# Aggregating a quad of edges on TensorE: 42-column and 126-column products tile by tile, behind one wait

## The chip, the cores and the metric

The kernel runs on one core of one Trainium2 chip. The metric is the device time of one execution in microseconds (us); smaller is better. Engines are named as in the profile: PE is TensorE's matmul, PEld its weight load, DVE is VectorE, ACT is ScalarE, POOL is GpSimd, SP is SyncE.

## The reference

One message-passing layer on a graph of 3125 nodes and 53125 edges, sorted by destination. A node has 32 scalars and 32 vectors of three (128 features); an edge has four attributes and ten basis lengths.

```python
h = relu(layernorm(x))
s0, s1 = fctp(h, node_vec1, W_sc0, W_sc1)          # the node's own path
y0, y1 = fctp(h, node_vec1, W_l10, W_l11)          # what neighbours read
w = silu(lengths @ W_fc1 / sqrt(10)) @ W_fc2 / sqrt(100)   # four weights of 32 per edge
w1, w2, w3, w4 = split(w)
x0s, x1s = y0[src], y1[src]                        # a gather by edge
mid0a = w1 * x0s * ea0
mid0b = w4 * einsum('eum,em->eu', x1s, ea1) / sqrt(3)
mid1a = (w2 * x0s)[:, :, None] * ea1[:, None, :]
mid1b = w3[:, :, None] * x1s * ea0[:, None, :]
agg = segment_sum(concat(mid0a, mid0b, mid1a, mid1b), dst) / 4
z0, z1 = fctp(agg, node_vec1, W_l20, W_l21)
out = x + sin(pi/8) * s + cos(pi/8) * z
```

## The kernel before

Edges are handled in **quads** of 512 (four tiles of 128 edges); there are 104 quads, eight to a turn of the loop (j = 0 to 7), 13 turns. Ahead of the loop a prologue normalises the nodes, writes the table of y to memory and fills the first buffers.

For each quad five engines do their part, each in its own written order, tied by semaphores:

- **POOL** gathers the rows of y by edge from memory into `y_src`, four indirect DMAs a quad (L341, 400 in the loop, for quads 4 to 103). It runs ahead by up to seven quads: it waits for the indices, which ACT copies (`idx_now`, L362) once DVE has read an earlier quad's rows (`y_free`, L676).
- **PE** makes the edge weights in two steps (`fc1`, L765, two passes of 512 columns; `fc2`, L770, eight passes of 128 columns, for the next quad), and then the **aggregation** of the quad: products times a 0/1 selection of the destination, scaled by the edge attributes. Four matmuls of 42 columns (`prod[..., 0, :]` by the ea0 part, L821) go to columns 0 to 41 of a PSUM bank, four of 126 columns (`prod[..., 1, :]` by the three ea1 parts, L825) to columns 42 to 167. Each matmul in f32 is two passes with a weight load each, so either run is eight passes in the trace ("the 42-run" and "the 126-run" below). After two quads of each turn (j = 2 and 5) comes a `linear` (L799 and L804, eight passes), which maps finished nodes to the output.
- **ACT** applies SiLU between fc1 and fc2 (L414).
- **DVE** multiplies weights by gathered rows: L665 and L668, after which `prod_a_done` tells that `prod[..., 0, :]` is complete, then L671, after which `prod_b_done` tells the same of `prod[..., 1, :]`. It then adds the bank of the quad before to the sums in SBUF (L601) and builds the selection of the next quad (`sel`, L559).

PE's order in an iteration of the loop is fc2 (next quad), fc1 (the one after), 42-run, 126-run, linear where there is one. Nothing but the order in the code and the semaphores decides it.

Of the kernel before, what the change touches and what calls it, by code (L numbers as in the profile page):

```python
# [42 lines left out]
TQ = 4  # L43
# [59 lines left out]
def edge_conv_program(nc, x, consts, fc1_w, src_idx, dst_tiles, dst_quads,  # L103
# [7 lines left out]
    with ctx:  # L111
# [6 lines left out]
        def sem(name):  # L118
            return ctx.enter_context(nc.semaphore(name))
# [102 lines left out]
        prod_b_done = sem("prod_b_done")  # L222
# [474 lines left out]
        def _(pe):  # L697
# [31 lines left out]
            for g in range(len(GROUPS)):  # L729
                transposes(g)  # L730
                if g:
# [8 lines left out]
                             start=True, stop=True).then_inc(s_win, 1)  # L740
# [23 lines left out]
            def fc1(col, group, i):  # L764
                nc.tensor.matmul(fc1_ps[i][0:HID, :], fc1_sb[:, group, :], len_sb[:, col],  # L765
                                 start=True, stop=True).then_inc(fc1_done, 1)

            def fc2(i):
                for t in range(TQ):
                    last = nc.tensor.matmul(w_ps[i][:, t * P:(t + 1) * P], h_sb[:, i, t * P:(t + 1) * P],  # L770
                                            fc2_sb[:, :], start=True, stop=True)
                last.then_inc(fc2_done, 1)
# [21 lines left out]
            def linear(half, n):  # L794

                pe.wait_ge(staged, n)
                pe.wait_ge(flushed, n)
                o = flush_ps[half][:, 0:P]
                nc.tensor.matmul(o, stage_sb[:, 0, half, :], w_sb[:, W_AGG:W_AGG + P], start=True, stop=False)  # L799
                for d in range(3):  # L800

                    cols = o.rearrange("p (k u) -> p k u", k=4)[:, 0:d + 2:d + 1, :]
                    wd = w_sb[:, W_DOT + 64 * d:W_DOT + 64 * (d + 1)].rearrange("p (k u) -> p k u", k=2)
                    last = nc.tensor.matmul(cols, stage_sb[:, 1 + d, half, :], wd, start=False, stop=(d == 2))  # L804
                last.then_inc(mapped, 1)

            pe.wait_ge(s_len, 16 * (len(LEN_CUTS) - 1))
            with nc.tensor.Fori(0, rounds) as r:
                with nc.tensor.Fori(0, TURNS) as b:
                    for j in range(BODY):  # L810
                        i = j % 2
                        step = r * QUADS + b * BODY + j

                        pe.wait_ge(silu_done, step + 2)
                        fc2((j + 1) % 2)
                        fc1(bass.ds((b + (j + 2) // BODY) * QE, QE), (j + 2) % BODY, i)

                        pe.wait_ge(sel_done, step + 1)
                        pe.wait_ge(prod_a_done, step + 1)
                        for t in range(TQ):  # L820
                            nc.tensor.matmul(agg_ps[i][:, 0:WIN], prod[:, i, t, 0, :], sel[:, i, t, 0, :],  # L821
                                             start=(t == 0), stop=(t == TQ - 1))
                        pe.wait_ge(prod_b_done, step + 1)
                        for t in range(TQ):
                            last = nc.tensor.matmul(agg_ps[i][:, WIN:NK * WIN], prod[:, i, t, 1, :],  # L825
                                                    sel[:, i, t, 1:NK, :].rearrange("p k n -> p (k n)"),
                                                    start=(t == 0), stop=(t == TQ - 1))
                        last.then_inc(agg_done, 1)
                        for k, at in enumerate(FLUSH_AT):
                            if j == at + 1:  # L830
                                linear(k, (r * TURNS + b) * 2 + k + 1)

            for _ in range(WARM_END):
                last = nc.tensor.matmul(w_ps[1][:, :], ones[:, :], h_t[:, 0:4, :].rearrange("p c f -> p (c f)"),
                                        start=True, stop=True)
# [84 lines left out]
```

## Time and profile before

| what | value |
|---|---|
| time, median of 3 runs | 552.61 us (551.49 to 560.17) |
| the profiled execution: span | 719.1 us |
| mean granted TensorE clock in it | 0.729 |
| PE busy | 599.2 us, 83% of the span |
| POOL busy | 408.6 us, 57% |
| DVE busy | 368.5 us, 51% |

The span runs from the first to the last instruction of the one profiled execution. That execution is 166.5 us longer than the median of the runs without a profile; a time of its own beside the span isn't listed, so its span is used. "Granted clock" is the share of full speed that TensorE's throttle let through: 1.00 is 2.4 GHz, 0.50 is 1.2 GHz. A PE shown busy need not be at its peak, since matmuls are pipelined and their ends are modelled.

### The profile page before, as it was taken

Reading aid. Unit: us, or ns where it says so; the run is one execution under the profiler, and the core shown is the slowest. Engines: PE = TensorE matmul, PEld = TensorE weight load, DVE = VectorE, ACT = ScalarE, POOL = GpSimd, SP = SyncE. Lnnn points to the kernel's source line nnn. Section 1 sums busy time; section 2 is a strip of 40 time slices with the busy share of each in tenths; the row PEclk is TensorE's granted clock in tenths of the full one; section 3 lists DMA queues with packets and bytes.
Section 4 is the critical chain, followed back from the end, with each engine's and each line's share of the span. In section 5 each row is a group of like instructions: output and inputs, shape, how many; then the busy total and the mean of one; then the engine's idle time right before and its main releaser. Section 6 shows DMA issues by size and latency. Waiting matters only on the chain.

```text
span 719.1 us, 10843 instructions
## 1 busy us (share of the span) xinstructions
PE 599.2 (83%) x3141; PEld 506.6 (70%) x3141; DVE 368.5 (51%) x1041; ACT 101.9 (14%) x286; POOL 408.6 (57%) x424
## 2 busy tenths in 40 slices
PE   7548979679979797967897786979797978899797
PEld 6537867567868586856786675868585867788686
DVE  6437456455436544545563455455464455445375
ACT  5443111001111011101111010111110111011010
POOL 7364566665556656656555656566666566555600
PEclk8777587685677667968577877587785588556799
DMA  8471111111111111111111111111111111111100
GB/s 226 123 193 31 31 51 40 44 51 36 40 51 38 42 44 44 44 51 40 40 47 40 44 41 43 47 44 39 49 44 40 47 40 44 44 40 40 51 4 15
DMA packets 25005, 37.08 MB, mean 52 GB/s; under 512 B 7213, under 2 KB 17581, under 8 KB 24757
## 3 DMA queue, kind: packets, MB, share of 16 engines
q0 software_dynamic: 13312, 27.30, 14.6%
q1 hardware_dynamic: 11685, 9.69, 5.0%
q8 instruction: 3, 0.05, 0.0%
q14 instruction: 5, 0.04, 0.0%
HBM read 33.49 MB, written 3.47 MB: 51 GB/s over the span
## 4 chain that ended last, share of the span: by engine, by line
PE 58%; another core or an unknown queue 30%; issue 5%; ACT 4%; DVE 1%; ACTq 0%; DVEq 0%
PE w_ps L770 17%; PE fc_ps L765 15%; PE agg_ps L825 11%; PE agg_ps L821 10%; ACT h_sb L414 2%; PE flush_ps L804 1%; PE win_ps L804 1%; ACT xn L374 1%; PE agg_ps L724 1%; ACT idx_now L362 1%; PE w_ps L724 1%; PE flush_ps L799 1%; PE fc_ps L713 0%; DVE agg L262 0%
## 5 line engine op out<-in xcount | busy, mean ns | idle before, releaser
L341 POOL DMA_INDIRECT y_src<-y_table,idx_now x400 | 388.0, 970 | 269.5 <-issue 135.5
L770 PE MATMUL w_ps<-c_sb,h_sb 100*128 100x128 f32 x840 | 160.6, 353 | 70.3 <-ACT h_sb L414 59.7
L821 PEld LDWEIGHTS agg_ps<-sel,prod 128*128 128x128 f32 x832 | 144.1, 242 | 85.7 <-issue 77.5
L770 PEld LDWEIGHTS w_ps<-c_sb,h_sb 100*128 100x128 f32 x840 | 145.7, 261 | 78.2 <-ACT h_sb L414 66.4
L825 PE MATMUL agg_ps<-sel,prod 128*128 128x126 f32 x832 | 162.2, 348 | 14.3 <-issue 14.1
L825 PEld LDWEIGHTS agg_ps<-sel,prod 128*128 128x128 f32 x832 | 139.1, 248 | 17.1 <-issue 17.1
L414 ACT ACTIVATE h_sb<-fc_ps 100x512 f32<-100x512 f32 x105 | 62.8, 598 | 578.4 <-PE fc_ps L765 328.7
L765 PE MATMUL fc_ps<-len_sb,fc_sb 80*100 (+1 forms) x212 | 144.3, 769 | 0.1
L821 PE MATMUL agg_ps<-sel,prod 128*128 128x42 f32 x832 | 135.3, 318 | 9.1 <-issue 9.0
L559 DVE SCALAR_TENSOR_TENSOR sel<-c_sb,dst_rel,ea_sb 128x168 f32<-128x168 f32 x420 | 137.3, 389 | 2.6 <-issue 0.2
L601 DVE TENSOR_TENSOR agg<-agg,agg_ps 128x168 f32 x105 | 34.2, 326 | 171.4 <-PE agg_ps L825 79.4
L665 DVE TENSOR_TENSOR prod<-w_ps,y_src 128x256 f32<-128x256 f32 x104 | 44.2, 425 | 99.9 <-remote 42.2
L671 DVE TENSOR_TENSOR prod<-w_ps,y_src 128x384 f32<-128x384 f32 x104 | 57.0, 548 | 0.0
L668 DVE TENSOR_TENSOR prod<-w_ps,y_src 128x384 f32<-128x384 f32 x104 | 57.0, 548 | 0.0
L765 PEld LDWEIGHTS fc_ps<-len_sb,fc_sb 80*100 80x100 f32 x212 | 40.0, 221 | 0.4 <-issue 0.4
L362 ACT COPY idx_now<-idx_sb 128x4 int32 (+1 forms) x107 | 19.7, 186 | 0.3 <-DVEq L676 0.3
L327 POOL DMA_INDIRECT y_src<-x_dram,idx_sb x16 | 15.3, 954 | 4.7 <-issue 4.7
L629 DVE SCALAR_TENSOR_TENSOR out_sb<-flush_ps,c_sb,out_sb 128x128 f32 x14 | 4.9, 350 | 25.2 <-remote 23.1
L804 PE MATMUL flush_ps<-c_sb,stage_sb 128*128 128x64 f32 x84 | 15.1, 335 | 0.0
L804 PEld LDWEIGHTS flush_ps<-c_sb,stage_sb 128*128 128x128 f32 x84 | 15.1, 262 | 0.0
L804 PE MATMUL win_ps<-c_sb,stage_sb 128*128 128x64 f32 x84 | 13.3, 305 | 0.0
L804 PEld LDWEIGHTS win_ps<-c_sb,stage_sb 128*128 128x128 f32 x84 | 13.1, 232 | 0.0
(90 smaller groups left out, 196.5 us busy)
## 6 DMA issues: line engine op xcount, KB each, us to landing
y_src<-y_table,idx_now POOLq DMA_INDIRECT x400
len_sb<-lengths_dram SPq DMA_DIRECT2D x3, 640.0 KB
out_dram<-out_sb SPq DMA_DIRECT2D x14, 128.0 KB
y_table<-xn SPq DMA_DIRECT2D x6, 256.0 KB
ea_sb<-edge_at_dram SPq DMA_DIRECT2D x1, 840.0 KB
out_sb<-x_dram SPq DMA_DIRECT2D x1, 832.0 KB
out_sb<-x_dram SPq DMA_DIRECT2D x1, 512.0 KB
c_sb<-consts_dram SPq DMA_DIRECT2D x1, 375.0 KB
```

The source lines that it names most:

```text
L341: pool.indirect_dma_start(y_src[:, slot, t, 0:FEAT], None, y_table[:, :], bass.IndirectOffsetOnAxis(idx_now[:, slot, t:t + 1], 0),).then_i ...
L414: nc.scalar.activation(h_sb[:, i, :], fc1_ps[i][0:HID, :], ACT.Silu, scale=C_FC1).then_inc(silu_done, 1)
L559: last = nc.vector.scalar_tensor_tensor(sel[:, i, t, :, :], iota.unsqueeze(1).to_broadcast([P, NK, WIN]), dst_rel[:, bass.ds(col + t, 1)], ...
L601: nc.vector.tensor_tensor(here, here, agg_ps[i][:, 0:NK * WIN].rearrange("p (k n) -> p k n", k=NK), ALU.add).then_inc(summed, 1)
L665: nc.vector.tensor_tensor(pr[:, :, :, 0, :], w[:, :, 0:2, :], y[:, :, 0:1, :].to_broadcast([P, TQ, 2, MUL]), ALU.mult)
L668: nc.vector.tensor_tensor(pr[:, :, 0, 1:4, :], w[:, :, 2:3, :].to_broadcast([P, TQ, 3, MUL]), y[:, :, 1:4, :], ALU.mult).then_inc(prod_a_d ...
L671: nc.vector.tensor_tensor(pr[:, :, 1, 1:4, :], w[:, :, 3:4, :].to_broadcast([P, TQ, 3, MUL]), y[:, :, 1:4, :], ALU.mult).then_inc(prod_b_d ...
L765: nc.tensor.matmul(fc1_ps[i][0:HID, :], fc1_sb[:, group, :], len_sb[:, col], start=True, stop=True).then_inc(fc1_done, 1)
L770: last = nc.tensor.matmul(w_ps[i][:, t * P:(t + 1) * P], h_sb[:, i, t * P:(t + 1) * P], fc2_sb[:, :], start=True, stop=True)
L804: last = nc.tensor.matmul(cols, stage_sb[:, 1 + d, half, :], wd, start=False, stop=(d == 2))
L821: nc.tensor.matmul(agg_ps[i][:, 0:WIN], prod[:, i, t, 0, :], sel[:, i, t, 0, :], start=(t == 0), stop=(t == TQ - 1))
L825: last = nc.tensor.matmul(agg_ps[i][:, WIN:NK * WIN], prod[:, i, t, 1, :], sel[:, i, t, 1:NK, :].rearrange("p k n -> p (k n)"), start=(t = ...
```

## The change

The 42-column and the 126-column matmul of one tile now stand next to each other, four tiles in turn, and PE waits for both sets of products ahead of the first. The accumulation flag `start` is set by the first 42-column matmul of a quad alone; the first 126-column one has `start=False`, and its columns lie in the same bank.

```diff
                         pe.wait_ge(sel_done, step + 1)
                         pe.wait_ge(prod_a_done, step + 1)
+                        pe.wait_ge(prod_b_done, step + 1)
                         for t in range(TQ):
                             nc.tensor.matmul(agg_ps[i][:, 0:WIN], prod[:, i, t, 0, :], sel[:, i, t, 0, :],
-                                             start=(t == 0), stop=(t == TQ - 1))
-                        pe.wait_ge(prod_b_done, step + 1)
-                        for t in range(TQ):
+                                             start=(t == 0), stop=(t == TQ - 1), skip_group_check=True)
                             last = nc.tensor.matmul(agg_ps[i][:, WIN:NK * WIN], prod[:, i, t, 1, :],
                                                     sel[:, i, t, 1:NK, :].rearrange("p k n -> p (k n)"),
-                                                    start=(t == 0), stop=(t == TQ - 1))
+                                                    start=False, stop=(t == TQ - 1), skip_group_check=True)
                         last.then_inc(agg_done, 1)
```

PE's rows for a plain quad (j = 1) before, from fc1 to the fc2 that follows; "waits" names the semaphores, `x3` three more of the same:

```order
L765 MATMUL fc_ps<-len_sb,fc_sb 100x512
L821 MATMUL agg_ps<-sel,prod 128x42 [waits prod_a_done,sel_done]
L821 MATMUL agg_ps<-sel,prod 128x42 x3
L825 MATMUL agg_ps<-sel,prod 128x126 [waits prod_b_done]
L825 MATMUL agg_ps<-sel,prod 128x126 x3
L814 REGISTER_ALU
L770 MATMUL w_ps<-c_sb,h_sb 128x128 [waits silu_done]
```

The same place in the changed kernel:

```order
L765 MATMUL fc_ps<-len_sb,fc_sb 100x512
L822 MATMUL agg_ps<-sel,prod 128x42 [waits prod_b_done,prod_a_done,sel_done]
L824 MATMUL agg_ps<-sel,prod 128x126
L822 MATMUL agg_ps<-sel,prod 128x42
L824 MATMUL agg_ps<-sel,prod 128x126
L822 MATMUL agg_ps<-sel,prod 128x42
L824 MATMUL agg_ps<-sel,prod 128x126
L822 MATMUL agg_ps<-sel,prod 128x42
L824 MATMUL agg_ps<-sel,prod 128x126
L814 REGISTER_ALU
L770 MATMUL w_ps<-c_sb,h_sb 128x128 [waits silu_done]
```

The four 126-column matmuls no longer stand together in front of the next fc2, and the wait for `prod_b_done` has moved ahead of all eight. A quad with a linear (j = 2), before:

```order
L825 MATMUL agg_ps<-sel,prod 128x126 [waits prod_b_done]
L825 MATMUL agg_ps<-sel,prod 128x126 x3
L796 ISA
L799 MATMUL flush_ps<-c_sb,stage_sb 128x128 [waits flushed,staged]
L804 MATMUL flush_ps<-c_sb,stage_sb 128x64
L804 MATMUL flush_ps<-c_sb,stage_sb 128x2x32 x2
```

The same place in the changed kernel:

```order
L822 MATMUL agg_ps<-sel,prod 128x42
L824 MATMUL agg_ps<-sel,prod 128x126
L796 ISA
L799 MATMUL flush_ps<-c_sb,stage_sb 128x128 [waits flushed,staged]
L804 MATMUL flush_ps<-c_sb,stage_sb 128x64
L804 MATMUL flush_ps<-c_sb,stage_sb 128x2x32 x2
```

Here one 126-column matmul instead of four stands directly ahead of the linear. DVE's, ACT's, POOL's and SP's rows are the same in both kernels.

## Rows read from the trace of the kernel before

**Rows 1.** The page's slices: granted clock in tenths, 40 slices of 18 us.

```profile
PEclk8777587685677667968577877587785588556799
```

**Rows 2.** Groups by line, POOL's gathers (busy, mean ns, idle before, releasers).

```profile
L341 POOL DMA_INDIRECT y_src<-y_table,idx_now x400 | 388.0, 970 | 269.5 <-issue 135.5 <-ACT idx_now L362 91.4 <-DVEq L676 42.7
```

**Rows 3.** Timeline of POOL: the first, the 12th and the last gather.

```profile
36.44 0.95 POOL L341 DMA_INDIRECT y_src<-y_table,idx_now  x1 [10.61 <-issue]
...
50.27 0.95 POOL L341 DMA_INDIRECT y_src<-y_table,idx_now  x1 [0.30 <-issue]
...
682.44 0.94 POOL L341 DMA_INDIRECT y_src<-y_table,idx_now  x1 [0.30 <-issue]
```

**Rows 4.** Timeline of PE, 50 to 58 us: a pause of the prologue, the loop's start.

```profile
50.57 2.08 PE L724 MATMUL agg_ps<-c_sb,y_src 128*128 128x128 f32 x8 [9.38 <-issue]
...
57.68 1.05 PE L770 MATMUL w_ps<-c_sb,h_sb 100*128 100x128 f32 x8
```

**Rows 5.** Timeline of PE, 163 to 195 us (start, duration, what).

```profile
163.21 2.08 PE L770 MATMUL w_ps<-c_sb,h_sb 100*128 100x128 f32 x8 [4.82 <-issue]
...
170.20 1.92 PE L770 MATMUL w_ps<-c_sb,h_sb 100*128 100x128 f32 x8
171.91 1.91 PE L765 MATMUL fc_ps<-len_sb,fc_sb 80*100 x2
173.61 1.77 PE L821 MATMUL agg_ps<-sel,prod 128*128 128x42 f32 x8
175.18 2.05 PE L825 MATMUL agg_ps<-sel,prod 128*128 128x126 f32 x8
177.02 1.92 PE L770 MATMUL w_ps<-c_sb,h_sb 100*128 100x128 f32 x8
...
190.54 2.05 PE L825 MATMUL agg_ps<-sel,prod 128*128 128x126 f32 x8
192.38 1.87 PE L770 MATMUL w_ps<-c_sb,h_sb 100*128 100x128 f32 x8
194.09 1.02 PE L765 MATMUL fc_ps<-len_sb,fc_sb 80*100 x2
```

**Rows 6.** Timeline of PE, 693 to 713 us.

```profile
693.76 1.11 PE L770 MATMUL w_ps<-c_sb,h_sb 100*128 100x128 f32 x8
...
699.11 0.98 PE L821 MATMUL agg_ps<-sel,prod 128*128 128x42 f32 x8
699.92 1.14 PE L825 MATMUL agg_ps<-sel,prod 128*128 128x126 f32 x8
700.89 1.06 PE L770 MATMUL w_ps<-c_sb,h_sb 100*128 100x128 f32 x8
...
708.87 1.06 PE L770 MATMUL w_ps<-c_sb,h_sb 100*128 100x128 f32 x8
...
712.40 1.02 PE L834 MATMUL w_ps<-h_t,ones 128*128 128x512 f32 x2
```

**Rows 7.** Stretches: length, busy by engine, granted clock, DMA share, GB/s.

```profile
163.30:193.90 30.60, 30.60 (x120) 26.28 (x121) 14.11 (x39) 2.72 (x8) 18.09 (x19) 0.50 0.15 39
690.00:710.00 20.00, 20.00 (x151) 17.41 (x151) 16.88 (x47) 3.40 (x10) 0.00 (x0) 1.00 0.02 7
```

**Rows 8.** Stretches around the first and the last rise of the loop.

```profile
88.10:91.60 3.50, 3.50 (x18) 3.50 (x17) 1.36 (x5) 0.00 (x0) 2.78 (x3) 0.50 0.13 37
91.70:95.00 3.30, 3.30 (x26) 2.80 (x25) 2.25 (x7) 0.68 (x2) 1.80 (x3) 1.00 0.14 40
...
678.20:682.10 3.90, 3.90 (x17) 3.58 (x17) 1.30 (x3) 0.00 (x0) 2.99 (x4) 0.50 0.19 50
682.20:690.00 7.80, 6.70 (x50) 5.71 (x49) 5.45 (x16) 1.36 (x4) 0.94 (x1) 1.00 0.10 17
```

**Rows 9.** Stretches around a fall of the clock.

```profile
607.90:610.30 2.40, 0.77 (x8) 0.63 (x6) 1.35 (x3) 0.61 (x2) 1.79 (x3) 1.00 0.21 55
610.60:614.00 3.40, 3.31 (x10) 1.88 (x10) 0.00 (x0) 0.00 (x0) 2.48 (x4) 0.50 0.19 47
```

**Rows 10.** Timeline of DVE: the last quad's products.

```profile
708.77 0.42 DVE L665 TENSOR_TENSOR prod<-w_ps,y_src 128x256 f32<-128x256 f32 x1 [1.49 <-issue]
709.11 0.55 DVE L668 TENSOR_TENSOR prod<-w_ps,y_src 128x384 f32<-128x384 f32 x1
709.57 0.55 DVE L671 TENSOR_TENSOR prod<-w_ps,y_src 128x384 f32<-128x384 f32 x1
```

## The prediction

> **What bounds the kernel now.** The first thing to see is that the profiled execution and the timed ones are not bound alike: the span is 719.1 us, the median 552.61. The groups by line tell where the difference lies: POOL's 400 gathers waited 91.4 us for the indices that ACT copies and 42.7 us for DVE's release [rows 2], 134.1 of the 166.5 us. Both come late only when the quads behind them are late, so in the trace PE was the brake.
>
> Without such waits POOL sets the pace. The first gather of the loop starts at 36.44 and the twelfth at 50.27 [rows 3]: 13.83 us for 11, 1.257 a gather, 5.03 us a quad. 100 quads from 36.44 take 503, to 539.4. From the last quad's products to the end of the span pass 10.3 us (719.1 - 708.77) [rows 10]. That is 549.8, and the 2.8 us left to the median must hold the landing of the last gather. So I read the timed runs as bound by POOL's 5.03 us a quad, with PE just fast enough.
>
> How fast PE is depends on its clock. At 1.00 (2.4 GHz) four quads, one linear among them as in every four, take from 693.76 to 708.87 [rows 6]: 3.78 us a quad. At 0.50 (1.2 GHz) four take from 163.21 to 192.38 [rows 5]: 7.29 us. POOL's 5.03 lies between. At the full clock PE has 1.25 us to spare a quad; at the half it loses 2.26, and once POOL's lead of seven quads is full, that loss is final. The slices show both levels all through the loop [rows 1].
>
> **What brings the clock back.** PE being busy does not do it by itself: from 163.30 to 193.90 it is busy 30.60 of 30.60 us and the clock stays at 0.50 [rows 7]. In the loop the clock rises 18 times. Each time PE had just done a 126-run and then at least half of the next fc2 (in four cases with the linear between them). The first is such: 88.10 to 91.60 holds a 126-run and an fc2, all at 0.50, and from 91.70 it is 1.00 [rows 8]; the rise at about 194 comes behind the 126-run of 190.54 and the fc2 of 192.38, and the fc1 behind it takes 1.02 us in place of 1.91 [rows 5]. None comes behind a 42-run. Not every 126-run with an fc2 brings a rise (175.18 and 177.02 don't [rows 5]), so the pair went ahead of every rise, but not every pair brought one.
>
> Here a rule of the skill speaks for another outcome. The Trainium skill, "TensorE: Matmul & The Clock Gate", section "Why this matters for your kernels", asks that TensorE be kept busy without a break to get the full clock. By that rule a PE that has fallen behind, and so never idles, would be back at 2.4 GHz within a quad, whatever the order of the columns, and the time would be rival A's; this trace does not agree, with its 30.6 us at 0.50.
>
> **The change part by part.** *The passes.* A quad has the same 16 aggregation passes and 16 weight loads. At 2.4 GHz the 42-run takes 0.81 us (699.11 to 699.92) and the 126-run 0.97 (to 700.89), together 1.78, or 0.111 a pass; at 1.2 GHz 1.57 and 1.84, together 3.41, 0.213 a pass [rows 5, 6]. The two runs cost nearly the same although one streams a third of the columns, so the columns don't set the pace. The small difference is a loan: the second short pass starts early, and the turn to 126 columns pays it back (0.81 is 0.08 under eight times 0.111, 0.97 is 0.08 over). The change makes four turns each way in place of one. If each turn pays and gives back, nothing: I take 0, because the sum of a whole quad is an even 0.111 a pass. If the three more turns only paid, 3 x 0.08 x 104 = 25 us at the full clock. For a gain from the order alone I see no row, as PE would have to beat 0.111.
>
> *The wait.* `prod_b_done` comes 0.46 us behind `prod_a_done` (709.57 - 709.11) [rows 10]. Behind this wait PE holds fc2, fc1 and the linear; DVE's sums (L601) and, through fc1, ACT's SiLU wait for them. When PE is behind, the products are long done and the wait is free; when PE is ahead and waits for gathers, it starts the quad 0.46 us later, out of 1.25 us to spare. Cost: 0.46 us once, at the last quad. If that slack weren't there, 104 x 0.46 = 48 us. POOL, ACT's copies and DVE's products are released by `prod_b_done` and fc1, never by the aggregation, so no queue of theirs is moved.
>
> *What stands ahead of fc2.* Before, at 1.2 GHz, eight 126-column passes and eight of fc2 make 3.55 us (175.18 to 177.02, and 171.91 - 170.20) without a short pass. After, two 126-column passes (0.43 us) are all that stands between the last 42-column pass and fc2. The stretch that preceded each of the 18 rises no longer exists. The price is that of each quad that then stays at 1.2 GHz.
>
> **The sum.** Let n quads run at 1.2 GHz and the rest catch up at 2.4 GHz on POOL's lead. The loop starts at 57.68 in the trace; 9.38 us ahead of it are a pause [rows 4] which I take the shorter runs not to have: 48.3. From the last PE pass of the quads to the end pass 6.7 us (719.1 - 712.40) [rows 6]. So the time is 48.3 + 7.29 n + 3.78 (104 - n) + 6.7. For all 104 it is 813; with the pause, 823. For n = 26, where the lead of seven quads covers little of the rest and 71 quads go at POOL's 5.03, it is 48.3 + 190 + 357 + 10.3 + 2.8, or about 608. A fall is needed first. One is seen where PE had worked 0.77 of 2.40 us [rows 9]; waiting for gathers PE idles 1.25 of 5.03 us and then has only the lean products, so falls are likely but not sure to be early. In the trace the clock is down by the slice that begins at 72 us [rows 1]. If the fall that isn't undone comes anywhere in the first half of the loop, n lies between 52 and 104. I take the middle, n = 78: 48.3 + 568.6 + 98.3 + 6.7 = 722 us. Against the median of 552.61 that is +31%; against the profiled 719.1, which holds pauses and both levels, a profile of the changed kernel should be well over 719, at a mean clock of 0.5 to 0.65.
>
> **Rivals.** *A. The clock comes back as before* (a rise needs only busy passes, or the mixed passes do as well). For it: the alternating passes stream as many columns in all. Against: 30.60 busy us at 0.50 [rows 7], in which stand 42-runs and 126-runs side by side. Time: POOL's pace, 549.8 to 560, so 553. *B. The clock falls less often*, since the lean 42-run no longer stands directly behind the idle time before the aggregation. For it: the fall behind 0.77 busy of 2.40 us. Against: POOL's floor of 549.8 leaves only 0.5% to gain, so over 2% faster needs gathers cheaper than 1.257 us without the profiler, and PE the bound; then down to 48.3 + 104 x 3.78 + 6.7 = 448. *C. Only the turns or the wait cost*, with the clock as before: 553 + 25 = 578, up to 601 with the wait; it decides only if PE has no slack at 2.4 GHz, against 3.78 to 5.03. That the change isn't what it says is excluded by PE's rows, where the tiles alternate.
>
> **How the numbers follow.** Chances: forecast 0.70, A 0.21, B 0.05, C 0.04. The forecast's own range is 600 (a quarter of the quads low) to 815 (all). A lies in 548 to 560, so a range that leaves out no more than 2 in 10 must reach from 548 to 815, and the stretch between 560 and 600 is thin. Faster by over 2% is B, 0.05; within 2%, about what a measurement of this kernel can tell from no change, is A, 0.21; slower is the forecast and C, 0.74.
>
> **What would show it.** Right: long stretches at 0.50 with PE busy throughout, few rises in the loop, POOL waiting for the indices far longer than 91.4 us, a quad at 0.50 still at 6.83 us without a linear (177.02 - 170.20), one at 1.00 near 3.5, the 16 passes at 0.213 and 0.111. Wrong step "passes": another cost a pass. Wrong step "wait": PE idle ahead of the 42-column pass with the clock at 1.00. The forecast is wrong if rises still come within a few quads of each fall, or if the clock doesn't fall in the timed runs at all.

## The result and the profile after

The changed kernel takes 806.45 us (median of 4, 804.55 to 806.57) against 554.47 (median of 4, 551.49 to 560.17): 1.4525 times as long, 95% interval 1.4448 to 1.4601. The profiled execution took 806.51 us with a span of 804.7, so about 2 us lie around a span. Ratios here and below compare the fast executions alone (those within 1.5% of the fastest of the same kernel) with those of the kernel before run beside them, so a ratio can differ a little from that of two medians.

The page after, PE's busy time (span and instructions), the granted clock in 40 slices of 20 us, and the chain that ended last, by engine. The slices answer to [rows 1].

```profile
PE 791.6 (98%) x3141; PEld 673.1 (84%) x3141; DVE 370.7 (46%) x1041; ACT 101.7 (13%) x286; POOL 406.7 (51%) x424
...
PEclk9965555555555555555555555555555555555555
...
PE 95%; POOL 2%; DMA 1%; DVE 1%; issue 1%; DVEq 0%; SPq 0%
```

Where [rows 1] go up and down all through the loop, the clock now falls in the third slice and doesn't return. PE is busy 98% of the span and holds 95% of the chain. The stretches say it sharply (length, busy by engine from PE on, granted clock, DMA share, GB/s):

```profile
30.00:45.60 15.60, 12.21 (x73) 9.78 (x72) 11.16 (x42) 9.30 (x22) 11.45 (x13) 0.89 0.76 157
45.70:800.00 754.30, 753.58 (x2909) 641.24 (x2909) 336.73 (x912) 70.08 (x206) 371.89 (x385) 0.50 0.14 36
```

From 45.70 to 800 us PE works 753.58 of 754.30 us, all of it at 0.50, which is 1.2 GHz. PE's timeline over the first quad of the loop, one in the middle and the end, and the stretch behind the loop:

```profile
43.67 1.15 PE L770 MATMUL w_ps<-c_sb,h_sb 100*128 100x128 f32 x8 [2.12 <-DVE out_sb L584]
44.66 1.02 PE L765 MATMUL fc_ps<-len_sb,fc_sb 80*100 x2
46.42 0.62 PE L822 MATMUL agg_ps<-sel,prod 128*128 128x42 f32 x2 [0.73 <-DVE prod L671]
...
49.96 1.92 PE L770 MATMUL w_ps<-c_sb,h_sb 100*128 100x128 f32 x8
...
152.36 1.92 PE L770 MATMUL w_ps<-c_sb,h_sb 100*128 100x128 f32 x8
154.07 1.91 PE L765 MATMUL fc_ps<-len_sb,fc_sb 80*100 x2
155.78 0.49 PE L822 MATMUL agg_ps<-sel,prod 128*128 128x42 f32 x2
156.06 0.77 PE L824 MATMUL agg_ps<-sel,prod 128*128 128x126 f32 x2
...
159.19 1.92 PE L770 MATMUL w_ps<-c_sb,h_sb 100*128 100x128 f32 x8
...
797.48 1.92 PE L833 MATMUL w_ps<-h_t,ones 128*128 128x512 f32 x2
799.19 0.63 PE L799 MATMUL flush_ps<-c_sb,stage_sb 128*128 128x128 f32 x2
...
800.42 0.44 PE L799 MATMUL win_ps<-c_sb,stage_sb 128*128 128x128 f32 x2
```

```profile
800.00:804.60 4.60, 1.48 (x13) 1.34 (x12) 0.70 (x2) 0.00 (x0) 0.00 (x0) 0.87 0.11 32
```

Behind the last quad come two passes of 512 columns that the kernel runs ahead of its last linears (L833). At 800.0 us, about 3 us behind the last 42-column pass, the clock is back at 1.00 for the first time since 45.7.

A quad without a linear takes 6.83 us (159.19 - 152.36), its 16 aggregation passes 3.41 (159.19 - 155.78), or 0.213 a pass: what [rows 5] had at this clock with the passes in whole runs. The alternation itself costs PE nothing. All 104 quads take 753.81 us (797.48 - 43.67), 7.25 each, where POOL's gathers would have let them pass at 5.03 [rows 3]. The groups show who waits now (busy, mean ns, idle before, releasers):

```profile
L341 POOL DMA_INDIRECT y_src<-y_table,idx_now x400 | 386.2, 965 | 330.4 <-ACT idx_now L362 230.9
...
L822 PE MATMUL agg_ps<-sel,prod 128*128 128x42 f32 x832 | 205.5, 350 | 0.7 <-DVE prod L671 0.7
...
L601 DVE TENSOR_TENSOR agg<-agg,agg_ps 128x168 f32 x105 | 34.6, 330 | 334.0 <-PE agg_ps L824 334.0
```

POOL's wait for the indices went from 91.4 us [rows 2] to 230.9, and DVE waits 334.0 us for the aggregation. PE waits for the second products only once, 0.7 us at the first quad (L822). Part of that is no cost of the moved wait, as PE stands idle at this place in the trace of before too (0.44 us ahead of 64.26).

### The profile page after: what moved, and what is told of

Its sections match the earlier page's. It is cut to its first block, busy times and chain, and to the rows that moved or that the text cites. A ratio compares the mean times of both kernels' runs of the same rounds, so it can differ in the third digit from the quotient of the medians.

```text
span 804.7 us, 10843 instructions
## 1 busy us (share of the span) xinstructions
PE 791.6 (98%) x3141; PEld 673.1 (84%) x3141; DVE 370.7 (46%) x1041; ACT 101.7 (13%) x286; POOL 406.7 (51%) x424
## 4 chain that ended last, share of the span: by engine, by line
PE 95%; POOL 2%; DMA 1%; DVE 1%; issue 1%; DVEq 0%; SPq 0%
PE agg_ps L824 29%; PE w_ps L770 22%; PE fc_ps L765 22%; PE agg_ps L822 15%; PE flush_ps L804 2%; PE win_ps L804 2%; POOL y_src L327 2%; PE flush_ps L799 1%; PE win_ps L799 1%; DMA y_src<-x_dram,idx_sb 1%; DMA idx_sb<-src_idx_dram 0%; PE win_ps L752 0%; PE agg_ps L752 0%; PE w_ps L833 0%; PE agg_ps L724 0%
## 5 line engine op out<-in xcount | busy, mean ns | idle before, releaser
L341 POOL DMA_INDIRECT y_src<-y_table,idx_now x400 | 386.2, 965 | 330.4 <-ACT idx_now L362 230.9
L822 PEld LDWEIGHTS agg_ps<-sel,prod 128*128 128x128 f32 x832 | 240.4, 334 | 112.8 <-issue 69.4
L824 PE MATMUL agg_ps<-sel,prod 128*128 128x126 f32 x832 | 321.4, 490 | 0.0
L824 PEld LDWEIGHTS agg_ps<-sel,prod 128*128 128x128 f32 x832 | 227.3, 333 | 0.0
L822 PE MATMUL agg_ps<-sel,prod 128*128 128x42 f32 x832 | 205.5, 350 | 0.7 <-DVE prod L671 0.7
L770 PE MATMUL w_ps<-c_sb,h_sb 100*128 100x128 f32 x840 | 202.3, 422 | 2.1 <-DVE out_sb L584 2.1
L765 PE MATMUL fc_ps<-len_sb,fc_sb 80*100 (+1 forms) x212 | 200.7, 1050 | 0.0
L770 PEld LDWEIGHTS w_ps<-c_sb,h_sb 100*128 100x128 f32 x840 | 190.1, 330 | 2.8 <-issue 2.5
L601 DVE TENSOR_TENSOR agg<-agg,agg_ps 128x168 f32 x105 | 34.6, 330 | 334.0 <-PE agg_ps L824 334.0
L671 DVE TENSOR_TENSOR prod<-w_ps,y_src 128x384 f32<-128x384 f32 x104 | 57.0, 548 | 0.0
L765 PEld LDWEIGHTS fc_ps<-len_sb,fc_sb 80*100 80x100 f32 x212 | 52.6, 286 | 0.0
L804 PEld LDWEIGHTS win_ps<-c_sb,stage_sb 128*128 128x128 f32 x84 | 18.9, 323 | 0.0
L804 PE MATMUL win_ps<-c_sb,stage_sb 128*128 128x64 f32 x84 | 18.7, 393 | 0.0
L620 DVE COPY agg<-blank 128x512 f32 x26 | 11.1, 427 | 3.8 <-DVE stage_sb L613 0.6
```

Of the source, the lines that this page charges most:

```text
L341: pool.indirect_dma_start(y_src[:, slot, t, 0:FEAT], None, y_table[:, :], bass.IndirectOffsetOnAxis(idx_now[:, slot, t:t + 1], 0),).then_i ...
L601: nc.vector.tensor_tensor(here, here, agg_ps[i][:, 0:NK * WIN].rearrange("p (k n) -> p k n", k=NK), ALU.add).then_inc(summed, 1)
L671: nc.vector.tensor_tensor(pr[:, :, 1, 1:4, :], w[:, :, 3:4, :].to_broadcast([P, TQ, 3, MUL]), y[:, :, 1:4, :], ALU.mult).then_inc(prod_b_d ...
```

## The experiments

Each kernel has one edit. The theory: with the 42-column and 126-column passes in turn, nothing brings the clock back once it has fallen. Its rivals: the wait for both sets of products, the turns between two shapes, or simply more to do ahead of fc2.

**The wait alone.** The runs stay whole as before, and both waits stand first. Against the kernel before:

```diff
                         pe.wait_ge(prod_a_done, step + 1)
+                        pe.wait_ge(prod_b_done, step + 1)
                         for t in range(TQ):
...
-                        pe.wait_ge(prod_b_done, step + 1)
```

> The two runs stay whole (42-run, then 126-run), only the wait for both sets of products stands ahead of them. Clock theory (the changed kernel is slow because no unbroken 126-run stands ahead of fc2, so PE stays at 1.2 GHz): 549 to 562 us, as before, mean clock well above 0.53. Wait theory (the moved wait holds PE up): most of the 252 us comes back, 790 to 810 us.

Measured: 555.43 us (550.01 to 560.69), ratio 0.9971, interval 0.9927 to 1.0014. No cost of the wait shows. Its profile has a span of 554.7 us, near its timed runs, and so shows what the profile of before, an execution of 719.1 us unlike the timed ones, could not (its mean clock was 0.729; the timed executions of the kernel before beside the experiments had 0.871 to 0.918). The same two stretches at the start of the loop as above:

```profile
46.90:53.60 6.70, 6.14 (x26) 5.61 (x27) 5.41 (x16) 0.48 (x2) 4.71 (x5) 0.50 0.19 49
53.70:166.00 112.30, 107.44 (x790) 90.70 (x788) 88.20 (x243) 20.05 (x58) 84.10 (x87) 1.00 0.21 55
```

The clock falls here too, at the first quad, as in the changed kernel. The difference is the way back: after one quad it is 1.00 and stays there for 112 us. PE's timeline at this place:

```profile
47.46 1.91 PE L822 MATMUL agg_ps<-sel,prod 128*128 128x42 f32 x8 [0.90 <-DVE prod L671]
49.16 2.05 PE L825 MATMUL agg_ps<-sel,prod 128*128 128x126 f32 x8
51.00 1.92 PE L770 MATMUL w_ps<-c_sb,h_sb 100*128 100x128 f32 x8
52.71 1.47 PE L765 MATMUL fc_ps<-len_sb,fc_sb 80*100 x2
54.02 0.98 PE L822 MATMUL agg_ps<-sel,prod 128*128 128x42 f32 x8
```

42-run, 126-run, fc2, and in the fc1 behind it (1.47 us in place of 1.91) the clock rises. The waits of this kernel (us in total, times, longest) also settle what bounds it:

```profile
POOL y_src L341 <- issue: 118.6, 388, 0.7
PE agg_ps L822 <- DVE prod L671: 57.2, 57, 1.5
...
POOL y_src L341 <- ACT idx_now L362: 6.3, 10, 2.5
```

POOL waits 6.3 us for indices in the whole loop and otherwise issues gather behind gather; PE waits 57.2 us for products. POOL is the bound.

**The wait as late as the new order lets it.** Against the changed kernel:

```diff
-                        pe.wait_ge(prod_b_done, step + 1)
                         for t in range(TQ):
                             nc.tensor.matmul(agg_ps[i][:, 0:WIN], prod[:, i, t, 0, :], sel[:, i, t, 0, :],
                                              start=(t == 0), stop=(t == TQ - 1), skip_group_check=True)
+                            if t == 0:
+                                pe.wait_ge(prod_b_done, step + 1)
```

> The interleaved order with the wait for the second products only behind the first 42-column matmul, as early as the order lets it. Clock theory: the wait is worth nothing, 804 to 807 with the clock at 0.50 from the first quads on. Rival (the wait for both sets lets PE idle ahead of the aggregation and so starts the fall, or delays each quad): 553 to 600.

Measured: 804.65, 721.67, 805.61 and 804.86 us. The profiled execution was the one of 804.65, with PE not waiting for L671 at all (0.0 us) and the clock at 0.50 from 60 to 790 us. So the wait isn't the cause. The mean granted clock of the execution of 721.67 was 0.594, against 0.527 and 0.528 in the other three: there the clock was back for a part of the loop, with the order unchanged. What let it back isn't shown, since that execution has no profile.

**Wide short passes.** The interleaved order with the 42-column matmuls widened to 126 columns (84 of them read by nobody; the columns in PSUM are laid out anew, and the linear reads the parts in that order). The same 16 passes, weights and waits:

```diff
...
-                            nc.tensor.matmul(agg_ps[i][:, 0:WIN], prod[:, i, t, 0, :], sel[:, i, t, 0, :],
+                            nc.tensor.matmul(agg_ps[i][:, 3 * WIN:6 * WIN], prod[:, i, t, 0, :],
+                                             sel[:, i, t, 0:3, :].rearrange("p k n -> p (k n)"),
...
-                            last = nc.tensor.matmul(agg_ps[i][:, WIN:NK * WIN], prod[:, i, t, 1, :],
+                            last = nc.tensor.matmul(agg_ps[i][:, 0:3 * WIN], prod[:, i, t, 1, :],
```

> The changed kernel's order and wait, but the four 42-column matmuls take 126 columns (the selections for the next two attributes are multiplied too, and their 84 columns are never read). As many passes and weight loads; by the weight-load pace of 0.213 and 0.111 us a pass none gets longer. Clock theory: every pass is now a full one, the clock rises again, 549 to 562 us, mean clock 0.8 or more. Wait theory and turn theory: nothing changes or it gets slower, 800 to 830 us.

Measured: 553.43 us (551.46 to 555.32), ratio 0.9994, interval 0.9963 to 1.0025. All 253 us are gone, with more columns to stream and the order and wait of the change untouched. The page (PE's time, the clock) and the group of the widened matmul:

```profile
PE 456.8 (83%) x3141; PEld 373.6 (68%) x3141; DVE 363.9 (66%) x1041; ACT 107.5 (20%) x286; POOL 407.0 (74%) x424
...
PEclk8997999999999999998989998999999989999998
...
L822 PE MATMUL agg_ps<-sel,prod 128*128 128x126 f32 x832 | 171.0, 288 | 79.9 <-DVE prod L671 79.9
```

PE is back to waiting for products (79.9 us), that is for POOL. This refutes the wait as the cause, and the order by itself. Both matmuls have one shape here, so it doesn't yet say whether turns between two shapes matter.

**Half as wide.** The same with `sel[:, i, t, 0:2, :]`, so 84 columns instead of 126 (42 read by nobody):

```diff
-                            nc.tensor.matmul(agg_ps[i][:, 3 * WIN:6 * WIN], prod[:, i, t, 0, :],
-                                             sel[:, i, t, 0:3, :].rearrange("p k n -> p (k n)"),
+                            nc.tensor.matmul(agg_ps[i][:, 3 * WIN:5 * WIN], prod[:, i, t, 0, :],
+                                             sel[:, i, t, 0:2, :].rearrange("p k n -> p (k n)"),
```

> The interleaved order with the short matmuls at 84 columns, halfway between 42 (806) and 126 (553); the 42 added columns are read by nobody. Clock theory: what the short passes leave unstreamed keeps the clock down, and it is the amount that matters. If 84 columns are enough, the clock returns after each fall and the time is POOL's pace, 550 to 562; if not, n = 104 again and 804 to 807. I expect the first (6 in 10). Rival (it is 'two different shapes in turn' that costs, not the columns): 806, as 84 and 126 still alternate. A time between 600 and 780 would say that the falls are undone only in part of the quads.

Measured: 553.53 us (551.34 to 555.53), ratio 0.9985, interval 0.9948 to 1.0021; mean clock 0.946, against 0.971 at 126 columns and 0.526 at 42. Two different shapes still alternate here, and nothing is lost, so the turns between shapes aren't the cause either.

**Extra passes on zeros, wide.** The changed kernel and, behind its 16 passes, four more matmuls of 126 columns that add zeros to the bank (a wait for the zeros and the flag `stop` of the matmul before are left out here):

```diff
...
+                        for t in range(TQ):
+                            last = nc.tensor.matmul(agg_ps[i][:, WIN:NK * WIN], prod[:, i, t, 1, :],
+                                                    blank[:, 0, :].to_broadcast([P, 3 * WIN]),
+                                                    start=False, stop=(t == TQ - 1), skip_group_check=True)
```

> The changed kernel with work added: behind the alternating matmuls of each quad, four more of 126 columns that add zeros (a broadcast zero as the moving operand) to the same sums, so that a run of eight full passes stands ahead of fc2 again. Clock theory: more work, yet back to 549 to 575 us, since a quad at 2.4 GHz then takes 3.78 + 8 x 0.111 = 4.67 us, under POOL's 5.03. If the clock has nothing to do with it: 104 x 8 x 0.213 = 177 us more than the changed kernel, about 984 us.

Measured: 556.66 us (555.64 to 562.95), ratio 1.0068, interval 1.0025 to 1.0111. With 832 more passes to do the kernel is 250 us faster than the changed one. Two stretches, then PE's timeline of a quad:

```profile
45.80:52.40 6.60, 5.99 (x28) 5.75 (x28) 3.75 (x11) 0.79 (x2) 4.71 (x5) 0.50 0.19 50
52.60:554.00 501.40, 488.86 (x3726) 427.29 (x3725) 328.26 (x904) 69.42 (x204) 370.03 (x380) 1.00 0.20 54
```

```profile
152.42 0.31 PE L823 MATMUL agg_ps<-sel,prod 128*128 128x42 f32 x2
152.56 0.47 PE L825 MATMUL agg_ps<-sel,prod 128*128 128x126 f32 x2
...
154.20 1.06 PE L829 MATMUL agg_ps<-blank,prod 128*128 128x126 f32 x8
155.10 1.06 PE L770 MATMUL w_ps<-c_sb,h_sb 100*128 100x128 f32 x8
```

The fall is where it was, the first wide run of zeros ends it, and from 52.60 the clock is 1.00 to the end. At this clock the 16 alternating passes take 1.78 us (154.20 - 152.42), 0.111 a pass, again what whole runs take [rows 6].

**Extra passes on zeros, narrow.** The control to it: the same four matmuls with 42 columns.

```diff
-                            last = nc.tensor.matmul(agg_ps[i][:, WIN:NK * WIN], prod[:, i, t, 1, :],
-                                                    blank[:, 0, :].to_broadcast([P, 3 * WIN]),
+                            last = nc.tensor.matmul(agg_ps[i][:, 0:WIN], prod[:, i, t, 1, :],
+                                                    blank[:, 0, :].to_broadcast([P, WIN]),
```

> The interleaved order with four extra matmuls on zeros a quad, as in the run with the wide zeros, but of 42 columns instead of 126: the same 832 added passes, a third of their columns. Clock theory: short passes thin the stretch further, the clock falls at the first quads and never returns; the changed kernel's 806.45 plus 104 x 8 passes of 0.213 us, which is 177, gives 984 us (975 to 995), mean clock about 0.52. Rival (any extra PE work between the aggregation and fc2 keeps the clock up, whatever its columns): 553 to 563 as with the wide zeros.

Measured: 985.32 us (983.56 to 988.03), ratio 1.7747, interval 1.7670 to 1.7824. The sum of the clock theory said 984. The page, with POOL's group:

```profile
PE 969.9 (99%) x3973; PEld 852.1 (87%) x3973; DVE 370.3 (38%) x1041; ACT 101.6 (10%) x286; POOL 398.1 (40%) x424
...
PEclk8855555555555555555555555555555555555555
...
L341 POOL DMA_INDIRECT y_src<-y_table,idx_now x400 | 377.6, 944 | 501.9 <-ACT idx_now L362 401.5
```

PE works 99% of the span and stays at 1.2 GHz. The same 832 passes with three times the columns are done in 429 us less.

**Zeros in one quad of eight.** The wide zeros only at j = 0 (the same two lines left out):

```diff
...
+                        if j == 0:
+                            for t in range(TQ):
+                                last = nc.tensor.matmul(agg_ps[i][:, WIN:NK * WIN], prod[:, i, t, 1, :],
+                                                        blank[:, 0, :].to_broadcast([P, 3 * WIN]),
+                                                        start=False, stop=(t == TQ - 1), skip_group_check=True)
```

> The interleaved order with the four wide matmuls on zeros in one quad of eight only (j = 0), 13 times in the loop. If one dense stretch is enough to bring the clock back, at most seven quads in a row run at 1.2 GHz, each 2.26 us behind POOL's 5.03, 16 us in all, which POOL's lead of seven quads covers: 552 to 565 with a mean clock between 0.75 and 1. If a stretch brings the clock back only now and then, 600 to 806. I expect the first (0.65). Rival (the turns or the wait cost the time): 806 and a little over.

Measured: 559.36 us (551.96 to 565.16), ratio 1.0051, interval 0.9998 to 1.0104, mean clock 0.828. The clock rises six times in the loop, each time 1 to 3 us behind a run of zeros that the turn brought round, and nowhere else. Each run of zeros that met the low clock was followed by a rise. One stretch at the low clock and the one behind it, then PE's timeline between them:

```profile
162.60:196.50 33.90, 33.90 (x136) 29.58 (x136) 15.88 (x45) 2.72 (x8) 25.67 (x28) 0.50 0.20 56
196.80:244.30 47.50, 45.20 (x332) 38.10 (x331) 34.98 (x98) 8.28 (x24) 36.22 (x38) 1.00 0.20 54
```

```profile
192.92 1.92 PE L831 MATMUL agg_ps<-blank,prod 128*128 128x126 f32 x8
194.63 1.92 PE L770 MATMUL w_ps<-c_sb,h_sb 100*128 100x128 f32 x8
...
199.14 1.06 PE L770 MATMUL w_ps<-c_sb,h_sb 100*128 100x128 f32 x8
```

PE is busy for all 33.90 us at 0.50, the last of them with the zeros and fc2, and the next fc2 runs at the full clock. The longest such stretch is 51 us. POOL waits only 6.0 us for indices in the whole execution, so its lead covers nearly all of what PE loses, and the time hardly moves. That separates a fall, which is cheap, from a fall with no way back.

**Two tiles at a time.** 42, 42, 126, 126, twice a quad; passes, columns and wait as in the changed kernel (the matmuls themselves, only indented further, are left out):

```diff
-                        for t in range(TQ):
+                        for u in range(0, TQ, 2):
+                            for t in (u, u + 1):
...
+                            for t in (u, u + 1):
```

> Two tiles at a time: 42, 42, 126, 126, twice a quad, all behind the wait for both products. Columns, passes and wait are those of the changed kernel; four 126-column passes stand together in place of two, and stand ahead of fc2. Clock theory in its strict form (an unbroken 126-run of eight passes and fc2 behind it): 804 to 807. In the looser form (the columns of a stretch add up, wherever they stand): the stretch of four long passes, fc2 and fc1 is a little denser than in the changed kernel, and the time is either near 806 or near 556, or one of the two from execution to execution, as with the swapped runs. Rival (turns between shapes cost): four turns in place of eight, so about halfway, 680.

Measured: 808.12, 713.42, 806.72 and 805.81 us; the first is the profiled one, with the clock at 0.50 throughout the loop. Halving the turns doesn't halve the loss (680 was the rival's figure); four long passes ahead of fc2 brought the clock back in none of the profiled quads. The execution of 713.42 had a mean clock of 0.608, against 0.525 and 0.526 in the others, so there it was back for a part of the loop; why stays unexplained.

**The runs swapped.** Both whole, the wait for both first, the 126-run ahead of the 42-run:

```diff
-                        for t in range(TQ):
-                            nc.tensor.matmul(agg_ps[i][:, 0:WIN], prod[:, i, t, 0, :], sel[:, i, t, 0, :],
...
                         for t in range(TQ):
                             last = nc.tensor.matmul(agg_ps[i][:, WIN:NK * WIN], prod[:, i, t, 1, :],
...
+                        for t in range(TQ):
+                            last = nc.tensor.matmul(agg_ps[i][:, 0:WIN], prod[:, i, t, 0, :], sel[:, i, t, 0, :],
```

> Both runs whole, the wait for both first, but the 126-run ahead of the 42-run, so it now follows fc1 and the 42-run stands ahead of fc2. Clock theory in its strict form (the 126-run must run on into fc2): about 806 us at a clock near 0.53. Clock theory in a wider form (the 126-run must stand whole beside any other run of full passes, fc1 will do): 549 to 562 us. Turn theory (alternating the shapes costs time by itself): 549 to 562 us, since there is one turn only.

Measured: five executions of one program, 804.31, 806.15, 561.83, 560.74 and 557.70 us. These are two outcomes, at mean clocks of 0.525 and 0.526 for the long executions and 0.920 to 0.950 for the short, and each form of the theory had foretold only one of them. No single ratio describes them; the three short ones stand at 1.0131 of before (1.0064 to 1.0197). The profile is of the 804.31:

```profile
PEclk8955555555555555555555555555555555555555
...
L341 POOL DMA_INDIRECT y_src<-y_table,idx_now x400 | 378.5, 946 | 335.8 <-ACT idx_now L362 233.9
```

No pass alternates here, yet this execution has the changed kernel's slices and its wait for indices. Where the 42-run comes between the 126-run and fc2, the clock may find its way back or not, and nothing here shows on what that hangs.

**The order of before with wide short passes.** The widening of above on whole runs (the new layout of the columns is left out):

```diff
...
                         pe.wait_ge(prod_a_done, step + 1)
                         for t in range(TQ):
-                            nc.tensor.matmul(agg_ps[i][:, 0:WIN], prod[:, i, t, 0, :], sel[:, i, t, 0, :],
+                            nc.tensor.matmul(agg_ps[i][:, 3 * WIN:6 * WIN], prod[:, i, t, 0, :],
+                                             sel[:, i, t, 0:3, :].rearrange("p k n -> p (k n)"),
...
```

> The order of the kernel before (two whole runs, two waits) with the 42-column matmuls at 126 columns; the 84 added columns are read by nobody. Clock theory: the falls of the kernel before, which cost it a lag behind POOL now and then, become rarer, as with the wide interleaved order: 549 to 555, ratio 0.990 to 1.000, a mean clock of 0.95 or more, and a narrower spread than 551 to 562. Rival (added columns cost their streaming): 84 x 8 columns at 2.4 GHz are 0.28 us a quad, 29 us in all if PE were the bound: 575 to 585; with POOL the bound, no change, but then the clock of the profile should not be higher than in the kernel with both waits ahead of whole runs (0.914).

Measured: 553.06 us (551.51 to 554.33), ratio 0.9984, interval 0.9950 to 1.0018. The mean clock is 0.972, above the 0.914 with narrow runs and both waits first (6 falls from the loop's start on, against 20), and the 12 times lie closer together than the 23 of before beside them (550.93 to 561.54). The median doesn't move, as POOL sets it. No version beats the kernel before.

## Why the prediction was right in its mechanism and short in its size

**The bound.** Right. With the runs whole and only the wait moved, POOL waits 6.3 us for indices and PE 57.2 us for products. The reading that PE at 0.50 was the brake of the profiled 719.1 us fits what followed.

**The passes.** Right to the digit: 0.213 and 0.111 us a pass in turn as in runs. The three further turns, bounded at 25 us, cost nothing.

**The wait.** Predicted at 0.46 us once, at the last quad; PE waited 0.7 us at the first, a part of it a wait that was there before, and 555.43 against 553.74 us with the wait alone. The bound of 48 us isn't approached.

**What brings the clock back.** Right in what the change takes away; too strict as a description. The 126-run with fc2 was named as what went ahead of each rise. In the kernel with 84 columns the clock comes back without any unbroken 126-run, and a 126-run that a 42-run parts from fc2 was enough in three of five executions. With the interleaved order too it was back for a part of the loop in two executions (0.594 and 0.608), so taking the stretch away made a return rare and not impossible. What holds over the changed kernel and the ten experiments is narrower: with the 42-column passes interleaved or last, 16 of 21 executions ran the loop at 1.2 GHz (mean clock 0.519 to 0.528), and with the same passes widened, or a wide run added, the clock returned in every execution. In all five profiles that stay at 0.50 through the loop it comes back at the loop's end, behind the two 512-column passes. Why the short passes keep it down is not shown; that they do, and not the wait or the turns, is.

**The size.** This step failed: "anywhere in the first half of the loop, n lies between 52 and 104", and of that the middle, 78. The fall comes at the first quad, at 45.7 us, and n was 104: 252 us lost (806.45 against 554.47) where 169 were forecast (722 against 552.61). The time still lies in the forecast's range because that range ran up to all 104 quads.

With n = 104 the prediction's formula gives 813. Its start of the loop is misread, as the fc2 of 57.68 is the prologue's last; the loop's first stands at 61.81. Less the pause that is 52.4 in place of 48.3, and 817 in place of 813. The changed kernel's loop began at 43.67, the quads took 753.81 in place of 758, the tail 7.2 in place of 6.7, and 1.8 lie around the span: 806.5.

Where the first fall comes, the trace of before had shown:

```profile
61.81 1.15 PE L770 MATMUL w_ps<-c_sb,h_sb 100*128 100x128 f32 x8 [1.96 <-DVE out_sb L584]
...
64.26 1.81 PE L821 MATMUL agg_ps<-sel,prod 128*128 128x42 f32 x8 [0.44 <-issue]
65.86 2.05 PE L825 MATMUL agg_ps<-sel,prod 128*128 128x126 f32 x8
67.70 1.92 PE L770 MATMUL w_ps<-c_sb,h_sb 100*128 100x128 f32 x8
```

The clock is 1.00 from 54.2 to 64.3 us and 0.50 from 64.4 to 91.6: it falls in the loop's first quad there as well. The prediction went by the slices, which show it down only from 72 us on [rows 1], and took the start of the fall as uncertain. In all twelve profiles of this case the fall comes 0.5 to 2.6 us behind the start of the loop's first fc2, and PE has waited 1.96 to 3.81 us just ahead of that fc2 (in the changed kernel 2.12, for DVE's `out_sb`). The wait for the products isn't needed for it: with the late wait PE doesn't wait for them at all, and the clock falls at 43.6 us. Once the way back was judged closed, that first fall was the one that counted.

**Rivals.** A, that busy passes of any order bring the clock back, had 0.21 and is refuted by 753.58 of 754.30 us. The rule beside it, to keep TensorE busy without a break, is that of the Trainium skill, "TensorE: Matmul & The Clock Gate", section "Why this matters for your kernels". The run with wide zeros agrees with it, with PE 96% busy and the clock at 1.00 from 52.6 us on; the run with narrow zeros, 99% busy and at 0.50, does not, so in this kernel busy time alone isn't enough. B's saving wasn't there, POOL's pace being the floor. C's price is nothing: 16 passes in turn take 1.78 us at the full clock as in runs, and the wait alone gives 555.43 us.

## What to carry to other kernels

When a trace shows two clock levels, ask of an edit not only what it costs at either level but whether it still leaves the stretch after which the clock used to rise; a fall is cheap while there is a way back, and a first fall without one costs the rest of the loop. Look for the first fall at the start of the loop, where the pipeline fills. Where matmuls are paced by something other than their columns, as here (42 and 126 columns alike 0.111 us a pass), widening the short ones is a cheap trial: it made the interleaved order as fast as the old one.

## What the runs showed of the hardware that wasn't expected

More work made the kernel faster: 832 added passes took the time from 806.45 to 556.66 us, while the same number of narrow ones took it to 985.32. One program can end in either of two times about 245 us apart (557.70 to 561.83 at a mean clock of 0.920 to 0.950, or 804.31 and 806.15 at 0.525 and 0.526, with the runs swapped), and two interleaved variants had one execution each between (721.67 at 0.594 and 713.42 at 0.608). What decides it stays open. And six stretches of up to 51 us at half the clock, with one quad in eight to end them, cost about 0.5% (interval 0.0 to 1.0%), as POOL's lead pays for them.
